# Edge MLP of a graph network: where VectorE's two scans of a unit stand among its bank evictions

**Trace summary.** One profiled execution on the slowest core, in us unless ns is written; L12 is line 12 of the kernel. 1 busy time (PEld: TensorE's weight loads), 2 busy tenths in 40 slices (PEclk: granted clock), 3 DMA queues, 4 the chain that ended last, 5 costly groups with the idle time before them and its releaser, 6 DMA issues. The chain is left out here.

```text
span 8300.1 us, 56302 instructions
## 1 busy us (share of the span) xinstructions
PE 4392.9 (53%) x15180; PEld 2106.7 (25%) x15263; DVE 3682.4 (44%) x8115; ACT 1847.8 (22%) x3355; POOL 5831.5 (70%) x5905
## 2 busy tenths in 40 slices
PE   4644416610079999999566565003767767544000
PEld 1101104410034444444243454001323323211000
DVE  8967637730045555555378544012433434333000
ACT  5856520000022222222100011001323323211000
POOL 3776777777577777752377676777777777777775
PEclk9755558755589999999767676556888878755555
DMA  7000011000212112211111232000111111122002
GB/s 199 15 4 23 15 33 15 7 6 7 75 13 23 17 20 23 22 14 19 15 14 32 50 36 23 13 13 13 21 22 11 11 13 14 21 33 38 9 7 66
DMA packets 389843, 212.89 MB, mean 26 GB/s; under 512 B 274273, under 2 KB 372357, under 8 KB 385009
## 3 DMA queue, kind: packets, MB, share of 16 engines
q0 software_dynamic: 189216, 56.84, 8.8%
q1 hardware_dynamic: 198760, 144.99, 7.2%
q10 hardware_dynamic: 1548, 7.40, 0.2%
HBM read 107.22 MB, written 101.53 MB: 25 GB/s over the span
## 5 line engine op out<-in xcount | busy, mean ns | idle before, releaser
L2740 POOL DMA_INDIRECT prop_rows<-step,places x1176 | 1147.6, 976 | 365.7 <-issue 357.5
L2436 PE MATMUL steps_mid_ps<-late_hid,w_self 128*128 128x500 f32 x1600 | 848.3, 681 | 239.6 <-DVE late_mid L2549 237.8
L1996 PE MATMUL emlp_mid_ps<-emlp_hid,w_self 128*128 128x512 f32 x1568 | 753.2, 614 | 77.3 <-DVE emlp_msgs L2120 77.3
L1934 POOL DMA_INDIRECT t_h<-msgs,tile_write x392 | 407.2, 1039 | 386.2 <-DVE msgs L1750 198.9
L2120 DVE TENSOR_SCALAR emlp_mid<-emlp_mid_ps,w_self_b 128x512 f32<-128x512 f32 x392 | 294.3, 751 | 645.0 <-PE emlp_mid_ps L2000 409.0
L763 POOL DMA_INDIRECT sorted_once<-low_a_data,low_a_place x392 | 392.7, 1002 | 227.2 <-issue 118.9
L1945 POOL DMA_INDIRECT msgs<-t_x,tile_src x392 | 395.3, 1008 | 174.8 <-issue 119.2
L2436 PEld LDWEIGHTS steps_mid_ps<-late_hid,w_self 128*128 128x128 f32 x1600 | 350.9, 224 | 653.3 <-issue 600.9
L763 POOL DMA_INDIRECT sorted_src<-high_a_data,high_a_place x392 | 396.0, 1010 | 141.5 <-issue 118.6
L2361 POOL DMA_INDIRECT t_y<-kept,b_write_i x392 | 393.0, 1003 | 145.0 <-issue 119.2
L1399 POOL DMA_INDIRECT t_agg<-msgs,a_write_i x392 | 397.4, 1014 | 119.5 <-issue 119.5
(11 more groups left out here) (461 smaller groups left out, 10118.7 us busy)
## 6 DMA issues: line engine op xcount, KB each, us to landing
prop_rows<-step,places POOLq DMA_INDIRECT x1176
emlp_same<-same_flat SPq DMA_DIRECT2D x14, 896.0 KB, 4.4
t_y<-zero SPq DMA_DIRECT2D x8, 1487.5 KB
close_done_rows<-t_y SPq DMA_DIRECT2D x25, 476.0 KB
step<-msgs SPq DMA_DIRECT2D x18, 448.0 KB, 2.7
sorted_once<-low_a_data,low_a_place POOLq DMA_INDIRECT x392
sorted_src<-high_a_data,high_a_place POOLq DMA_INDIRECT x392
msg_rows<-t_h,a_gather POOLq DMA_INDIRECT x392
```

The costliest lines, as they stand in the source:

```text
L1934: pool.indirect_dma_start(out=out, out_offset=bass.IndirectOffsetOnAxis(ap=tiles[2][:, c * CHUNK + k:c * CHUNK + k + 1], axis=0), in_=resu ...
L1996: last = nc.tensor.matmul(mid_ps[:, i % 2, :], w[what][:, j, h * P:(h + 1) * P], hid[:, u % 2, j, :], start=(j == 0), stop=(kind == "m" an ...
L2436: last = nc.tensor.matmul(banks["mid"][:, h, 0:M], w["self"][:, j, h * P:(h + 1) * P], self.hid[:, u % 2, j, :], start=(j == 0), stop=(j = ...
L2740: pool.indirect_dma_start(out=rows[:, g, k * width:(k + 1) * width], out_offset=None, in_=table, in_offset=bass.IndirectOffsetOnAxis(ap=ga ...
```

**Old kernel.**

| | us |
|---|---|
| median of 3 runs (8299.21 to 8303.11) | 8302.03 |
| the profiled execution's own time | 8301.86 |
| its span | 8300.1 |
| PE busy over the span | 4392.9 (53%) |
| DVE busy over the span | 3682.4 (44%) |
| POOL busy over the span | 5831.5 (70%) |
| PE busy in the stretch 2800 to 3200 us | 381.22 of 400 |
| DVE busy in the same stretch | 217.33 of 400 |

**Task.**

```python
def _L1_gnn_ref(x, edge_index, pre_w1, pre_b1, pre_w2, pre_b2, conv_w, conv_b, post_w1, post_b1, post_w2, post_b2):
    h = jax.nn.relu(x @ pre_w1 + pre_b1) @ pre_w2 + pre_b2          # [n, 256]
    src, dst = (edge_index[0], edge_index[1])
    msg = jax.nn.relu(h[src] @ conv_w + conv_b)                     # [e, 256]
    agg = jax.ops.segment_sum(msg, dst, num_segments=h.shape[0])
    h = jnp.concatenate([h, agg], axis=-1)
    out = jax.nn.relu(h @ post_w1 + post_b1) @ post_w2 + post_b2
    return jnp.tanh(out)

h = jnp.maximum(_layernorm(x, axis=-1), 0.0)
x = x + _L1_gnn_ref(h, edge_index, ...)
```

**Change tried.** The helpers for a unit's middle banks and scans now handle one half (h) at a call. In an m unit the first scan stands behind the eviction of the first message bank and the second behind that of the first middle bank; in a z unit one scan stands behind each of the two evictions. What is computed, the lag of two units, the number of instructions and the work of the other engines are the same.

```diff
-            def middle(u, first):
-                if u >= MIDS:
+            def middle(u, first, h):
+                if u >= MIDS and h == 0:
 
                     v = u - MIDS
                     dve.wait_ge(added, 2 * (v // Q) + v % Q // QUAD + 1)
-                for h in range(2):
-                    take(u, first + h, mid[:, u % MIDS, h, :], "self_b")
-
-            def scan(c, n):
-                if n == 0:
+                take(u, first + h, mid[:, u % MIDS, h, :], "self_b")
+
+            def scan(c, n, h):
+                if n == 0 and h == 0:
                     dve.wait_ge(same_in, 16 * (c + 1))
-                dve.wait_ge(mid_ok, banks_before[order["m", c, n]] + 2)
-                wait(dve, scanned, Q * c + n)
+                if h == 0:
+                    dve.wait_ge(mid_ok, banks_before[order["m", c, n]] + 2)
+                    wait(dve, scanned, Q * c + n)
                 a = 512 * n
-                for h in range(2):
-                    before = msgs[:, h, a - 1:a] if n else (msgs[:, h, E - 1:E] if c else 0.0)
-                    last = nc.vector.tensor_tensor_scan(msgs[:, h, a:a + 512], same[:, a:a + 512],
-                                                        msgs[:, h, a:a + 512], before, ALU.mult, ALU.add)
-                last.then_inc(scanned, 1)
+                before = msgs[:, h, a - 1:a] if n else (msgs[:, h, E - 1:E] if c else 0.0)
+                done = nc.vector.tensor_tensor_scan(msgs[:, h, a:a + 512], same[:, a:a + 512],
+                                                    msgs[:, h, a:a + 512], before, ALU.mult, ALU.add)
+                if h == 1:
+                    done.then_inc(scanned, 1)
...
             for u, (kind, c, q) in enumerate(units):
                 if kind == "m":
+                    take(u, 0, msgs[:, 0, 512 * q:512 * (q + 1)], "msg_b")
+                    if q >= LAG:
+                        scan(c, q - LAG, 0)
+                    take(u, 1, msgs[:, 1, 512 * q:512 * (q + 1)], "msg_b")
+                    middle(u, 2, 0)
+                    if q >= LAG:
+                        scan(c, q - LAG, 1)
+                    middle(u, 2, 1)
+                else:
                     for h in range(2):
-                        take(u, h, msgs[:, h, 512 * q:512 * (q + 1)], "msg_b")
-                    middle(u, 2)
-                    if q >= LAG:
-                        scan(c, q - LAG)
-                else:
-                    middle(u, 0)
-                    if q < LAG:
-                        scan(c, Q - LAG + q)
+                        middle(u, 0, h)
+                        if q < LAG:
+                            scan(c, Q - LAG + q, h)
```

**Estimate beforehand.** TensorE sets the edge MLP's pace and VectorE's late evictions stop it: 77 us of stops plus 32 us of slower matmuls, less 12 us kept, give a 97 us gain, so 8205 us, between 8180 and 8250 us.

**After the run.** New time over old: 0.9885, so faster.

| | before | after |
|---|---|---|
| median, us | 8302.03 | 8206.48 (8198.71 to 8209.19) |
| ratio to before, 95% interval | | 0.9885 (0.9873 to 0.9897) |
| span of the profiled execution, us | 8300.1 | 8204.8 |
| edge MLP: first matmul on a message bank to the start of the last tanh, us | 2319.4 to 4045.0: 1725.6 | 2317.2 to 3946.2: 1629.0 |

The edge MLP is 96.6 us shorter, the span 95.3 us: what the stage gained is the gain of the kernel. A fourth execution of the kernel before took 15429.83 us, far above the other three, and is not in its median.

A forecast was written before the change was run, and what follows sets the result against it.

The forecast's parts named there:

- The forecast of 97 us: Edge MLP: gain from 109 us of VectorE's lateness less 12 us kept, 7 us a chunk.
- The stops end: Edge MLP: TensorE's 41 stops, each ended by the eviction of a message bank, cost 77.3 us that the change recovers.
- The slower matmuls belong to the same cost: Edge MLP, w_self group: 32 us of slower matmuls count with the stops as the cost of VectorE's lateness.
- One scan fits between two evictions: VectorE, edge MLP: 1.1 us per bank are free; a scan there delays the next eviction some 0.2 us, absorbed by the second bank.
- The order in the z units (rows of the targets) has no share: Edge MLP, units other than message units: no term in the sum; a follow-up forecast kept the whole gain without their new order.
- What remains: Edge MLP: 12 us kept for leftovers of the longest stops and late starts, estimated from 14 chunks at 0.85 us.
- GpSimd can follow: GpSimd, edge MLP: it waits 164.1 us for VectorE's results, 11.7 us a chunk, so it can follow a 7 us gain.

**Why the prediction was right, and where a step of it missed.**

**The main cause.** Before, VectorE did both scans of a unit (2.45 us) behind its last eviction, with row work (norms, splits and results of other sets) behind them, and so came late to the next unit's first bank; TensorE, with two PSUM buffers for its banks, stopped 41 times for 77.3 us. In the new order no scan is left at the end of a unit, TensorE stops 14 times for 13.4 us, and the edge MLP takes 1629.0 us instead of 1725.6. The amount of work moved sets the amount of stop removed: with only the first of the two scans moved and the second left at the end of the unit, the three stops of a steady chunk went from 1.33, 2.47 and 2.1 us to at most 0.16, 1.29 and 0.92 us, and the kernel stood at 0.9920 of the time before (0.9904 to 0.9937) instead of 0.9885 (0.9873 to 0.9897). Leaving all scans out gave 0.9869 (0.9853 to 0.9886). On the chip of these runs, where the kernel before took 8295.5 us, the scans cost 107 us in the old place (8295.5 - 8188.2) and 13 us between the evictions (8201.4 - 8188.2, in the kernel that changes the message units alone).

**The forecast of 97 us.** It was built as 77 us of stops, plus 32 us of matmuls that ran slower behind them, less 12 us that would remain. The median fell by 95.6 us and the stage by 96.6 us.

- *The stops end.* Right: 63.9 of 77.3 us went.
- *The slower matmuls belong to the same cost.* Right: TensorE's 1568 middle-layer matmuls (the w_self group) fell from 753.2 to 727.8 us with the same instructions. In the 6 us behind a stop of 2.47 us the granted clock had been 0.72; behind a stop of 0.33 us it is 1.00, the upper level of 2.4 GHz. TensorE had stood idle before the drop, but not every stop of 2.1 to 2.5 us had one: behind 15 of these 23 stops the group of eight was slow, 5.23 to 5.40 us, and behind the other 8 it took 3.70 us. The Trainium skill ("TensorE: Matmul & The Clock Gate", section "What's actually happening") says that the chip sets this clock by how busy the engine has recently been. The rows before and after agree with it, by the 0.72 and the 1.00.
- *One scan fits between two evictions.* Right, and a close fit. The free time beside an eviction was put at 1.1 us; it is nearer 1.0 us, since groups of two banks start 3.43 us apart (3113.76 and 3117.19 us before) and an eviction takes 0.70 us. A scan of 1.27 us makes the next eviction only slightly late, which the second PSUM buffer takes up. With both scans put behind the first message bank the fit breaks: 72 stops of 47.5 us, and only 0.9939 (0.9922 to 0.9955) of the time before.
- *The order in the z units (rows of the targets) has no share.* It did not enter the sum; with both scans put back behind both evictions there, the ratio was 0.9883 (0.9866 to 0.9899), no different.
- *What remains.* Too small: 12 us were kept, and 20 us stayed, 13.4 us of stops and 6.6 us of slower matmuls (727.8 - 98 x 3.60 - 368.4). For the steady chunks the size was right: each keeps one stop of 0.33 us and two groups of eight at 3.82 instead of 3.60 us, 0.77 us where 0.85 us had been estimated. But I had put all of it down to late evictions, and the largest piece is another: one stop of 8.46 us at the start of the stage, with a group of 5.18 us behind it instead of 3.60, about 10 us together.

**The step that missed: "GpSimd can follow".** I had divided GpSimd's wait of 164.1 us for VectorE by 14 chunks and called 11.7 us a chunk its slack. That wait is not spread over the chunks. It is two waits at the end of the stage, 83.8 and 80.3 us; the view from 2318 to 4100 us has a third behind them:

```profile
POOL t_h L1934 <- DVE msgs L1750: 198.9, 3, 83.8
```

```profile
3864.91 0.97 POOL L1934 DMA_INDIRECT t_h<-msgs,tile_write  x1 [83.82 <-DVE msgs L1750]
3982.51 0.97 POOL L1934 DMA_INDIRECT t_h<-msgs,tile_write  x1 [80.32 <-DVE msgs L1750]
```

So nothing in that row spoke for the stretch where GpSimd still fetches rows ahead of TensorE. There the changed kernel ran into it once, as VectorE's and TensorE's timelines show:

```profile
2456.36 0.62 DVE L1721 TENSOR_REDUCE emlp_pre_m_mean<-msgs 128x28 f32<-128x448 f32 x1 [10.16 <-DMA msgs<-t_x,tile_src]
...
2459.91 5.18 PE L1996 MATMUL emlp_mid_ps<-emlp_hid,w_self 128*128 128x512 f32 x8 [8.46 <-DVE emlp_msgs L2120]
```

VectorE stood 10.16 us waiting for fetched rows, and the eviction behind it in its order came late for that. The wait row names VectorE, but it was a DMA that VectorE waited for. Before, the same reduction started at 2452.16 us without such a wait. Because of the 10 us left there, stops and pace together gave 89.3 us (63.9 + 25.4) and not 97. Gains that the sum did not have made up the difference: 4.5 us of waits for split rows and 2.8 us that the rows do not assign. That the sum came out within 2 us of the measured gain is in part luck.

In the steady chunks GpSimd did follow, but with nothing left over. From the first result write of one chunk to that of the next it took 112.4 us before (2746.77 to 3196.26 us for four chunks), where TensorE took 122.8 us a chunk (2728.45 to 3219.74 us). After, it takes 115.06 us (2764.99 to 3225.21 us), as much as TensorE (2716.21 to 3176.44 us). Whether GpSimd would hold back a further gain with the scans in place, no run shows.

**What to carry to other kernels.**

Where an engine evicts banks for TensorE and does other work as well, look at the free time beside each eviction and put the other work there in pieces that fit; a block behind the last eviction of a unit adds to whatever comes next and is paid as a stop. The price of a stop is more than its idle time when the clock falls behind it, so add the longer durations of the same matmuls. And a total of waiting time is slack only if it lies where the work gets faster: look at how many waits it is made of, and where, before dividing it.

**What the runs showed of the hardware that was not expected.**

GpSimd's indirect DMAs take longer on GpSimd when VectorE scans, and longer still in the new order. The mean for fetching the targets' rows in this stage was 1003 ns before, 981 ns without scans, and 1099 ns after:

```profile
L1945 POOL DMA_INDIRECT msgs<-t_x,tile_dst x381 | 418.5, 1099 | 116.1 <-issue 116.1
```

The single records show the same. Of GpSimd's indirect DMAs in the stage after, the 278 that ran beside a scan took 1.30 us on the mean and 823 others 0.99 us; before, 237 took 1.16 us and 869 others 0.98 us.

At the start of the stage this counts. In the timelines GpSimd came to the first fetch behind the awaited rows at 2451.01 us before, 2455.20 us after and 2444.88 us without scans. VectorE had ended the eviction ahead of the reduction at 2452.09 us before, 2446.20 us after and 2444.70 us without scans; so after, it asked for the rows 5.9 us earlier than before while GpSimd was 4.2 us later. The two add up to the wait of 10.16 us; as an estimate from these rows, about 6 us of it are earlier demand and about 4 us later supply. Without scans the rows were there at 2447.42 us, and TensorE's stop was 1.02 us. In the Trainium skill, "SBUF — State Buffer", section "Who interferes with whom", a VectorE instruction with two inputs in SBUF contends with a GpSimd instruction that reads SBUF. The scan has two such inputs, and the run without scans fits this by its 981 ns; that this is the cause of the longer DMAs was not tested by itself. Why the same scans slow GpSimd more when they stand alone than in pairs stays open.
